# A top-2 mixture of experts beside two attentions: each token goes only through its two experts, by way of DRAM

**Profiler page.** One profiled execution on the slowest core, in us unless ns is written; L12 is line 12 of the kernel. 1 busy time (PEld: TensorE's weight loads), 2 busy tenths in 40 slices (PEclk: granted clock), 3 DMA queues, 4 the chain that ended last, 5 costly groups with the idle time before them and its releaser, 6 DMA issues.

```text
span 1731.6 us, 24602 instructions
## 1 busy us (share of the span) xinstructions
PE 1485.0 (86%) x8749; PEld 712.7 (41%) x8749; DVE 1209.2 (70%) x2836; ACT 788.2 (46%) x1521; POOL 412.9 (24%) x532
## 2 busy tenths in 40 slices
PE   2278879889999999879999999878999999689994
PEld 1111211234444445324544444434444445456663
DVE  3478997887777676897777776887676673754444
ACT  0046656655444555445455455544455555222221
POOL 5200220022141421232141322222221222243233
PEclk9568997889999999989999999988999999799998
DMA  1310211000110200100020200100000100000010
GB/s 34 90 42 13 62 34 38 11 10 10 41 49 23 65 22 22 35 10 22 19 59 22 71 22 23 35 10 23 13 22 24 32 13 13 25 22 16 25 37 12
DMA packets 59149, 50.84 MB, mean 29 GB/s; under 512 B 6883, under 2 KB 48788, under 8 KB 59028
## 3 DMA queue, kind: packets, MB, share of 16 engines
q1 hardware_dynamic: 59028, 49.27, 9.8%
HBM read 34.17 MB, written 14.68 MB: 28 GB/s over the span
## 4 chain that ended last, share of the span: by engine, by line
PE 64%; DVE 24%; issue 4%; ACT 3%; DMA 2%; POOL 2%; SPq 1%; POOLq 0%; DVEq 0%; ACTq 0%
PE psum L1067 62%; DVE mx L895 10%; DMA qs<-mrows 2%; ACT ebuf L679 1%; DVE acc L1055 1%; ACT hid L698 1%; DVE prodr L813 1%; DVE hid L996 1%; DVE sg_e L1061 1%; SPq L498 1%; DVE on L842 1%; DVE rtmp L765 0%; DVE rs L766 0%; DVE rtmp L764 0%; DVE prod L813 0%
## 5 line engine op out<-in xcount | busy, mean ns | idle before, releaser
L895 DVE TENSOR_REDUCE mx<-psum 128x2 f32<-128x1024 f32 x512 | 614.2, 1221 | 133.6 <-PE psum L1067 125.3
L679 ACT ACTIVATE ebuf<-psum 128x512 f32<-128x512 f32 x1024 | 544.2, 597 | 307.6 <-PE psum L1067 304.7
L1067 PE MATMUL psum<-ks,qs 48*128 48x512 bf16 x1024 | 218.4, 411 | 83.4 <-DVE mx L895 49.2
L1067 PE MATMUL psum<-ebuf,vbuf 128*32 128x512 f32 x2048 | 289.2, 642 | 0.0
L1067 PE MATMUL psum<-w_buf,hid 128*128 128x128 f32 x2048 | 261.7, 282 | 7.3 <-ACT hid L698 3.8
L1067 PEld LDWEIGHTS psum<-w_buf,hid 128*128 128x128 f32 x2048 | 245.1, 194 | 50.4 <-issue 18.6
L1067 PE MATMUL psum<-qs,ks 51*128 51x512 bf16 x1024 | 242.8, 402 | 25.0 <-DMA qs<-mrows 11.8
L1067 PE MATMUL psum<-h2T,w_buf 128*128 128x512 f32 x512 | 248.6, 609 | 8.6 <-DVE sc L921 1.8
L698 ACT ACTIVATE hid<-psum,cols 128x1024 f32<-128x1024 f32 x128 | 142.6, 1114 | 243.3 <-PE psum L1067 243.3
L1055 DVE SCALAR_TENSOR_TENSOR acc<-psum,ew,acc 128x128 f32<-128x128 f32 x256 | 77.8, 346 | 147.8 <-PE psum L1067 145.1
L1067 PEld LDWEIGHTS psum<-qs,ks 51*128 51x128 bf16 x1024 | 61.4, 95 | 230.3 <-ACT ebuf L679 142.8
(11 more groups left out here) (193 smaller groups left out, 1470.2 us busy)
## 6 DMA issues: line engine op xcount, KB each, us to landing
w_buf<-in_L_ffn_W_dram SPq DMA_DIRECT2D x64, 256.0 KB, 3.0
qk_parts<-parts SPq DMA_DIRECT2D x96, 128.0 KB, 2.4
qs<-qk_parts SPq DMA_DIRECT2D x64, 96.0 KB, 2.2
ks<-qk_parts SPq DMA_DIRECT2D x64, 96.0 KB, 2.2
xin<-in_L_attn_x_dram SPq DMA_DIRECT2D x8, 256.0 KB, 2.8
fin<-in_L_attn_x_dram SPq DMA_DIRECT2D x4, 512.0 KB, 5.5
out_dram<-fin SPq DMA_DIRECT2D x4, 512.0 KB, 3.2
qs<-mrows SPq DMA_DIRECT2D x64, 6.0 KB
```

Source lines behind the costliest of these rows:

```text
L679: act.activation(ebuf[:, g % 2, 2 * half + hd, :], score[n % SCORE_BANKS][:, :], ACT.Exp, scale=ATT_SCALE).then_inc(exp_done, 1)
L895: nc.vector.tensor_reduce(mx[:, j % 2, :, j // 2], bank[:, 0:2 * HALF].rearrange("p (a n) -> p a n", a=2), X_AXIS, ALU.max).then_inc(freed ...
L1067: return pe.matmul(dst, lhsT, rhs, start=first, stop=last, **kw)
```

**Old kernel.**

| | before |
|---|---|
| median of 3 runs | 1734.09 us (1728.5 to 1735.28) |
| the profiled execution: time / span | 1733.3 us / 1731.6 us |
| TensorE matmul busy | 1485.0 us, 86% |
| VectorE busy | 1209.2 us, 70% |
| ScalarE busy | 788.2 us, 46% |
| GpSimd busy | 412.9 us, 24% |
| mean granted TensorE clock | 0.935 of full speed |
| DMA traffic | 50.84 MB, mean 29 GB/s |
| chain that ended last | TensorE 64%, VectorE 24%, issue 4%, ScalarE 3%, DMA 2%, GpSimd 2% |

**Computes.**

```python
h = _layernorm(x, ln2_g, ln2_b).reshape(B * S, D)      # D = 128
logits = h @ gate_w + gate_b                            # E = 8 experts
topv, topi = jax.lax.top_k(logits, 2)
gw = jax.nn.softmax(topv, axis=-1)
ew = jnp.sum(jax.nn.one_hot(topi, E, dtype=h.dtype) * gw[..., None], axis=1)
hid = jax.nn.relu(jnp.einsum('td,edf->etf', h, W1) + b1[:, None, :])     # f = 512
out_e = jnp.einsum('etf,efd->etd', hid, W2) + b2[:, None, :]
moe = jnp.einsum('etd,te->td', out_e, ew)
return x + moe.reshape(B, S, D)
```

**Modification.** Tokens are routed. After the top two experts are picked, TensorE counts each token's rank within its expert (RANKS), VectorE turns ranks into row numbers and finds the expert that owns each tile of 128 rows (OWNERS), and GpSimd scatters the normalised rows to DRAM by 16 indirect DMAs a batch (SCATTER). 2 x 1,024 rows over 8 experts fit in at most 23 tiles of 128 rows whatever the routing; each tile is loaded, turned (ENTER), passed through its expert's two layers with weights loaded for that tile from an address read at run time, and written back to DRAM in pairs. GpSimd gathers each token's two rows by 16 indirect DMAs (GATHER) and VectorE adds them with their weights (COMBINE). The eviction of EXPERT moves from VectorE to ScalarE. All plan times are set anew. The core of the diff:

```diff
+SLOTS = 2 * TILES + EXPERTS - 1
+SLOT_PAIRS = (SLOTS + 1) // 2
...
 def expert_tokens(b):
-    e0 = b * EXPERTS
-    for c in range(FC):
-        yield (HIDDEN, e0, c)
-    for e in range(EXPERTS):
-        for q in range(FC):
-            yield (EXPERT, e0 + e, q)
-            if e + 1 < EXPERTS:
-                yield (HIDDEN, e0 + e + 1, q)
+    q0, n0 = b * SLOT_PAIRS, b * SLOTS
+    yield (ENTER, q0, 0)
+    for q in range(SLOT_PAIRS):
+        yield (HIDDEN, n0 + 2 * q, 0)
+        if q:
+            yield (EXPERT, q0 + q - 1, 0)
+        if 2 * q + 1 < SLOTS:
+            yield (HIDDEN, n0 + 2 * q + 1, 0)
+        if q + 1 < SLOT_PAIRS:
+            yield (ENTER, q0 + q + 1, 0)
+    yield (EXPERT, q0 + SLOT_PAIRS - 1, 0)
+    for stage in (GATHER, COMBINE):
+        for j in range(HT):
+            yield (stage, b, j)
+def tiles_of(q):
+    b, p = q // SLOT_PAIRS, q % SLOT_PAIRS
+    return range(SLOTS * b + 2 * p, SLOTS * b + min(2 * p + 2, SLOTS))
...
+        scattered = after + ROUTE_AT[-1][2]
+        for q in range(ROW_BUFS):
+            yield scattered + 0.01, (LOAD_TILES, SLOT_PAIRS * b + q, 0)
+        for n in range(W_BUFS):
+            yield scattered + 0.02, (LOAD_EXPERT, SLOTS * b + n, 0)
+        for (stage, i, j), step in zip(expert_tokens(b), EXPERTS_AT):
+            yield after + step, (stage, i, j)
+            if stage == ENTER and i + ROW_BUFS < SLOT_PAIRS * (b + 1):
+                yield after + step + EXPERT_LOAD, (LOAD_TILES, i + ROW_BUFS, 0)
+            if stage == EXPERT:
+                yield after + step + EXPERT_LOAD, (WRITE_ROWS, i, 0)
+                for n in tiles_of(i):
+                    if n + W_BUFS < SLOTS * (b + 1):
+                        yield after + step + EXPERT_LOAD, (LOAD_EXPERT, n + W_BUFS, 0)
...
+        hid = [sb(f"hid{i}", [P, FC, P]) for i in range(HID_BUFS)]
+        ht = [sb(f"ht{i}", [P, 2 * P]) for i in range(2)]
+        rows_in = [sb(f"rows_in{i}", [P, 2, D]) for i in range(ROW_BUFS)]
+        rows_out = [sb(f"rows_out{i}", [P, 2, D]) for i in range(2)]
+        y_rows = sb("y_rows", [P, 2, TILES, D])
...
-            def load_expert(ei):
-                need(sp, freed["acc_step"], FC * (ei - 1))
-                sp.dma_start(w1_buf[ei % 2][:, :], w1_dram[ei % EXPERTS]).then_inc(w_loaded[ei % 2], 16)
-                sp.dma_start(w2_buf[ei % 2][:, :, :], w2_dram[ei % EXPERTS]).then_inc(w_loaded[ei % 2], 16)
+            def load_tiles(q):
+                b, p = q // SLOT_PAIRS, q % SLOT_PAIRS
+                n = len(tiles_of(q))
+                sp.wait_ge(scattered, 16 * 2 * TILES * (b + 1))
+                need(sp, freed["ht_ready"], q - ROW_BUFS + 1)
+                sp.dma_start(rows_in[q % ROW_BUFS][:, 0:n, :],
+                             z_dram[2 * P * p:2 * P * p + n * P, :].rearrange("(t p) d -> p t d", p=P))\
+                    .then_inc(rows_loaded[q % ROW_BUFS], 16)
+            def load_expert(n):
+                b, i = n // SLOTS, n % SLOTS
+                before = n - W_BUFS
+                sp.wait_ge(owner_ready, b + 1)
+                if before >= 0:
+                    sp.wait_ge(freed["y_ready"], SLOT_PAIRS * (before // SLOTS) + before % SLOTS // 2 + 1)
+                e = sp.value_load(owner[0:1, b % 2, i:i + 1], min_val=0, max_val=EXPERTS - 1)
+                sp.dma_start(w1_buf[n % W_BUFS][:, :], w1_dram[bass.ds(e * D, D), :]).then_inc(w_loaded[n % W_BUFS], 16)
+                sp.dma_start(w2_buf[n % W_BUFS][:, :, :], w2_dram[bass.ds(e, 1)].rearrange("a p c d -> p (a c) d"))\
+                    .then_inc(w_loaded[n % W_BUFS], 16)
+            def write_rows(q):
+                b, p = q // SLOT_PAIRS, q % SLOT_PAIRS
+                n = len(tiles_of(q))
+                sp.wait_ge(freed["y_ready"], q + 1)
+                for j in range(HT):
+                    need(sp, gathered[j], 64 * b)
+                sp.dma_start(y_dram[2 * P * p:2 * P * p + n * P, :].rearrange("(t p) d -> p t d", p=P),
+                             rows_out[q % 2][:, 0:n, :]).then_inc(rows_written[q % 2], 16)
...
+            def scatter(b, j):
+                if j == 0:
+                    pool.wait_ge(freed["pos_ready"], b + 1)
+                    pool.wait_ge(z2_ready, b + 1)
+                    need(pool, freed["ht_ready"], SLOT_PAIRS * b)
+                    if b == 0:
+                        pool.wait_ge(rows_cleared, 32)
+                for k in range(2):
+                    for t in (2 * j, 2 * j + 1):
+                        pool.indirect_dma_start(
+                            out=z_dram[:, :], out_offset=bass.IndirectOffsetOnAxis(ap=row_at[:, b % 2, k, t:t + 1], axis=0),
+                            in_=z2[:, t, :], in_offset=None).then_inc(scattered, 16)
+            def gather(b, j):
+                if j == 0:
+                    for slot_buf in range(2):
+                        pool.wait_ge(rows_written[slot_buf], 16 * (SLOT_PAIRS // 2) * (b + 1))
+                pool.wait_ge(owner_ready, b + 1)
+                for k in range(2):
+                    for t in (2 * j, 2 * j + 1):
+                        pool.indirect_dma_start(
+                            out=y_rows[:, k, t, :], out_offset=None, in_=y_dram[0:SLOTS * P, :],
+                            in_offset=bass.IndirectOffsetOnAxis(ap=row_at[:, b % 2, k, t:t + 1], axis=0))\
+                            .then_inc(gathered[j], 16)
...
+                elif stage == ENTER:
+                    bank = job.take(act)
+                    n = len(tiles_of(i)) * P
+                    act.activation(ht[i % 2][:, 0:n], bank[:, 0:n], ACT.Identity, bias=c2_col, scale=g2_col)\
+                        .then_inc(freed["ht_ready"], 1)
                 elif stage == HIDDEN:
                     bank = job.take(act)
-                    e = i % EXPERTS
-                    act.activation(hid[i % 2][:, :, j, :], bank[:, 0:2 * HALF].rearrange("p (a n) -> p a n", a=2), ACT.Relu,
-                                   bias=b1_cols[:, e * FC + j:e * FC + j + 1]).then_inc(freed["hid_ready"], 1)
+                    b, n = i // SLOTS, i % SLOTS
+                    if n == 0:
+                        act.wait_ge(owner_ready, b + 1)
+                    for c in range(FC):
+                        ins = act.activation(hid[i % HID_BUFS][:, c, :], bank[:, c * P:(c + 1) * P], ACT.Relu,
+                                             bias=b1_tile[:, b % 2, n, c:c + 1])
+                    ins.then_inc(freed["hid_ready"], 1)
+                elif stage == EXPERT:
+                    bank = job.take(act)
+                    n = len(tiles_of(i))
+                    need(act, rows_written[i % 2], 16 * (i // 2))
+                    act.activation(rows_out[i % 2][:, 0:n, :], bank[:, 0:n * D].rearrange("p (t d) -> p t d", d=D), ACT.Copy)\
+                        .then_inc(freed["y_ready"], 1)
...
+            def slots_of(b, bank):
+                n_of = bank[:, TILES * EXPERTS:(TILES + 1) * EXPERTS]
+                ranks = bank[:, 0:TILES * EXPERTS].rearrange("p (t e) -> p t e", e=EXPERTS)
...
+                nc.vector.tensor_scalar(row_at[:, b % 2], slot_f[:, :, :], -1.0, None, ALU.add)\
+                    .then_inc(freed["pos_ready"], 1)
+            def owners(b):
+                link(nc.vector.tensor_tensor(end_tile[:, :], first_tile[:, :], n_tiles[:, :], ALU.add))
...
+                nc.vector.tensor_copy(owner[:, b % 2, :], owner_f[:, :])
+                link(nc.vector.tensor_tensor(owned_b[:, :, :, :], owned[:, :, :].unsqueeze(2)
+                                             .broadcast_to([P, SLOTS, FC, EXPERTS]),
+                                             b1_cols.rearrange("p (e c) -> p c e", c=FC).unsqueeze(1)
+                                             .broadcast_to([P, SLOTS, FC, EXPERTS]), ALU.mult))
+                nc.vector.tensor_reduce(b1_tile[:, b % 2], owned_b[:, :, :, :], X_AXIS, ALU.add).then_inc(owner_ready, 1)
...
-                elif stage == EXPERT:
-                    bank = job.take(dve)
-                    b, e = i // EXPERTS, i % EXPERTS
-                    if e == 0:
-                        dve.wait_ge(freed["acc_begun"], b + 1)
-                        dve.wait_ge(ew_ready, b + 1)
-                    else:
-                        dve.wait_ge(freed["acc_step"], FC * (i - 1) + j + 1)
-                    for t in range(2):
-                        at = acc[:, b % 2, 2 * j + t, :]
-                        ins = nc.vector.scalar_tensor_tensor(at, bank[:, t * D:(t + 1) * D], ew[:, 2 * j + t, e:e + 1], at,
-                                                             ALU.mult, ALU.add)
-                    ins.then_inc(freed["acc_step"], 1)
+                elif stage == COMBINE:
+                    dve.wait_ge(gathered[j], 64 * (i + 1))
+                    dve.wait_ge(freed["acc_begun"], i + 1)
+                    for k in range(2):
+                        for t in (2 * j, 2 * j + 1):
+                            at = acc[:, i % 2, t, :]
```

(102 more changed lines are left out.)

128 lines of the change are left out of this document (89 added, 39 removed), and 8 rows, old and new, of the table EXPERTS_AT.

**Predicted.** TensorE was taken to bound the 24 middle pairs before the change, VectorE after it. Saving 6.4 us a pair gives 154 us, with the tail counted even: 1734 - 154 = 1580 us, between 1515 and 1665.

**Effect.** Faster: a run takes 5.0% less time than it did.

The changed kernel takes 1648.8 us, median of 4 runs (1636.2 to 1651.6), against 1734.2 us of the kernel before: a ratio of 0.950, 95% interval 0.9445 to 0.9555. The profiled execution took 1651.6 us, its span is 1649.9 us.

What follows compares the result with a forecast made beforehand.

Steps and rivals of the forecast that it cites:

- TensorE binds the 24 pairs of the old kernel: Middle stretch, kernel before: a pair takes 48.8 us, TensorE is busy for 91% and VectorE for 76%, so TensorE bounds.
- experts would fall from 16.7 to 6.5 us of TensorE a pair: Middle stretch: expert matmuls of 16.7 us a pair go, 23 matmuls at 282 ns come; with transposes TensorE saves some 9.4 us.
- VectorE would stay at about 36 us a pair: Middle stretch: VectorE saves 2.6 us a pair and gets about 1.7 back for combining adds, ranks and owners: 37.2 becomes 36.3.
- VectorE then binds all 24 pairs, at 42.4 us each (154 us gained): Middle stretch after the change: VectorE's 36.3 us at 85.5% busy take 42.4 us; 6.4 of TensorE's 9.4 us a pair arrive.
- the tail would neither gain nor lose: Last 250 us, without scores: TensorE loses about 75 us of work; the chain from route to combine gives all of it back.
- The way to a slower kernel: Reload, hidden, expert and eviction at about 30 us a pair of tiles: tail over 100 us longer, about 1840 us; slower: 0.06.

**Why the prediction was near, and what was off.**

The forecast was 1580 us, between 1515 and 1665; measured were 1648.8. The direction and the main cause were right, the size was not: 85 us were gained where 154 were expected, and the time lies near the upper end of the range. Of the 69 us between, the 24 head pairs of the middle stretch make 48 and the tail without scores makes 24; small differences the other way make the rest.

The main cause of the 85 us gained is TensorE's expert work: it falls from 510 to 206 us. With only the expert matmuls of the old kernel cut to about that share (24 of 64), and no row moved, the time was 1551.9 us, 182 us under the old kernel's 1734. The routed kernel keeps 85 of them. Of the other 97 (100 between the two traces), 66 us lie in the tail (212 us there against 278), 27 us in the middle stretch, and 7 us in the first eight pairs, where neither kernel has experts or routing.

**That TensorE binds the 24 pairs of the old kernel** was right for most of them. With 8.0 us of VectorE's reductions taken off every pair, the old kernel's middle pairs fell only from 48.2 to 46.7 us. In the two route pairs of a batch 3.6 of the 8.0 us arrived, so VectorE had a part there already.

**That experts would fall from 16.7 to 6.5 us of TensorE a pair** was right in size, in part by luck: over the kernel it was 510 us that became 206, 15.9 and 6.4 a pair. The 6.5 were 23 matmuls at 282 ns, but 282 ns is the length of one of the two overlapping records that a matmul leaves in the trace. By busy time a matmul took 256 ns (79.8 us for 312 matmuls in 624 records), which gives 5.9 us, and at the lower clock after the change 280 ns. But TensorE's other work, unchanged, took 65 us more at a mean granted clock of 0.871 instead of 0.935, and ranks and turns took 39 us. Counted together, TensorE was busy for 200 us less, not 304. The sum had 9.4 us a pair, 301 over all 32, and left the clock out; in the 24 middle pairs TensorE's busy time fell by 6.1 us a pair, from 44.5 to 38.4.

**That VectorE would stay at about 36 us a pair** was right in size: over the 24 pairs it was 34.9 us before and 35.0 after. The forecast saw it as a trade of adds for adds. In fact expert adds that kept VectorE busy for 78 us went and combining adds of 24 us and the route's chains came, and VectorE's short operations waited longer for GpSimd, as the last section shows.

**That VectorE then binds all 24 pairs, at 42.4 us each (154 us gained),** is the step that failed; measured were 43.8 us and 106 us. Of the 48 us between, 33 are the 1.4 us by which a pair was longer than forecast, and 15 are the base: the old kernel's pairs were taken as 48.8 us from one window and measure 48.2. That the pair came out so near is luck, as the mechanism was another. The sum took VectorE for busy 85.5% of the time everywhere, as where it led; measured are 80%. It spread both engines' work evenly over a batch, and it isn't even: a batch's first two pairs hold the route and hardly any expert work. Of the batch looked at, only 12.4 us of TensorE's expert work stood there; all of it went, and TensorE's busy time in them still did not fall (81.9 and 82.9 us), as its other work ran at a lower clock, 0.68 instead of 0.85 in the second pair. VectorE got the rank and owner chains on top. Its busy time in the second pair rose from 44.6 to 55.7 us, and the first two pairs together went from 102.2 to 110.7 us. The other six fell from 294.1 to 251.3 us, and there TensorE is still busy for 92%. Taking 8.0 us of VectorE off every pair of the changed kernel gave 6.6 us in each route pair and 1.7 us in each of the others: VectorE binds two pairs of eight, not all.

**That the tail would neither gain nor lose** was 24 us off: 253.6 became 278.0 us. The forecast counted about 75 us of saved TensorE work there and gave all of it back to the chain through DRAM. The work was sized well: expert matmuls in the tail fall from 126 to 56 us. What it is worth was not: cut alone in the old kernel, it shortens the tail by 41 us, as its linear attention and routing remain; and the routed chain costs 66 us there. These 66 us stand around the experts: 53 us more before the first expert matmul (rank and owner chains, the scatter, the first loads), 26 us more behind the last (write and gather), 13 us less in between. With a quarter of the indirect DMAs the tail was 32 us shorter, nearly all of it before and behind the experts; with a fourth weight buffer, 17 us. Even if the two added up, they would not reach 66; what is left, above all in the 75 us before the first expert matmul that remain with few indirect DMAs (37 without routing), was not taken apart.

**The way to a slower kernel** (about 30 us a pair of tiles) was far off: a pair of tiles takes 18 to 20 us beside the head pairs and 12 us in the tail.

**The new placement of the attention stages** had no term in the prediction. Put alone into the old kernel it made it 105 us slower, and the old kernel with its matmuls cut gained 182 us without it, so the gain does not need it. Whether that kernel would gain more with times set for it, and what the routed kernel would take with the old times, stays open.

**What to carry to other kernels.**

Sum an engine's saving over the stretches in which its work really stands, not over the mean of a period: where one part of a batch has the saved work and another the added chain, the first gains and the second loses, and the bounds differ. Ask also at what clock the work that stays will run: here it took 65 us more at a lower granted clock, while 304 us were saved. Work that is hidden beside other work in the steady stretch shows in the tail, where scatter, load, compute, write and gather stand in a row; price that chain link by link before calling it even. In a kernel with fixed in-order lists, a placement that was set for one amount of work can cost 6% with another.

**What the runs showed of the hardware.**

GpSimd holds up some of VectorE's short operations for up to 2 us. Here is VectorE and GpSimd in the route pair of the changed kernel (timeline: start, length, engine, line, operation):

```profile
1109.42 2.34 POOL L778 TENSOR_TENSOR sg_e<-sg_e,s_all 128x1024 f32<-128x1024 f32 x1
1109.46 0.22 DVE L1003 TENSOR_REDUCE first_tile<-y_rows 128x8 f32<-128x64 f32 x1
1109.72 0.22 DVE L1004 SCALAR_TENSOR_TENSOR y_rows<-first_tile,psum 128x64 f32<-128x64 f32 x1
1109.97 1.94 DVE L1007 TENSOR_TENSOR y_rows<-pick,y_rows 128x128 f32<-128x128 f32 x1
1111.84 2.34 POOL L781 TENSOR_TENSOR fin<-fin,sg_e 128x1024 f32<-128x1024 f32 x1
1111.95 0.29 DVE L1009 TENSOR_REDUCE slot_f<-y_rows 128x16 f32<-128x128 f32 x1
1112.27 1.94 DVE L1012 TENSOR_SCALAR row_at<-slot_f 128x16 uint32<-128x16 f32 x1
```

The conversion to row numbers takes 174 ns in its shortest case and 1.94 us here; it ends at 1114.21, when the GpSimd operation beside it ends at 1114.18. The product of L1007 (292 ns in its shortest case) ends just behind its own neighbour in the same way, while the reductions and the operation that reads PSUM beside the same neighbours keep their 0.22 and 0.29 us. Summed over VectorE's operations on SBUF alone that took over 100 ns more than the shortest case of their kind, the time above it is 54 us in the kernel before and 87 us in the changed one, 33 us more. Nearly all of it (54 and 86 us) is in operations that overlap a GpSimd operation and end with it, within 250 ns. With the new placement of the attention stages alone, and nothing routed, it is 72 us: the placement by itself makes 18 us of such waits. With the route's chains that is why VectorE's total didn't fall, though 78 us of adds gave way to 24. The Trainium skill, "SBUF — State Buffer", section "SBUF: two separate sides", calls the port pair that VectorE and GpSimd share an exclusive lock, which is taken by the one that starts first and held for the whole instruction, and which VectorE needs in a 2-port mode or, against a GpSimd operation that reads SBUF, with two SBUF inputs. The trace agrees as far as it goes: the product with two SBUF inputs waits, the reductions and the operation with one SBUF input and one from PSUM don't. That the conversion to row numbers runs in a 2-port mode would fit its wait, but no row names the mode.

The indirect DMAs themselves, at 128 rows of 512 bytes each, keep GpSimd for 0.94 to 0.96 us in the median and follow each other at 1.25 us. Combining adds that ran beside them and no other GpSimd operation took 340 to 353 ns, as long as alone (shortest 340, median 351).

TensorE's granted clock is lower in stretches where its work is thin. In the route part of the tail (1390 to 1434 us), TensorE is busy for 20 of 44 us and is granted 0.54 of 2.4 GHz, which is the 1.2 GHz level for nearly all of that stretch. Beside the experts of the third batch, at 92% busy (910 to 954 us), it is granted the whole 2.4 GHz.
